# Two attentions and a Sinkhorn stage on one core: first products gated on their weights alone, the second attention's first rows begun inside the first one, a copy and two products moved

### What does this kernel compute?

```python
h = tok(x)                    # qkv, q = max over 4 strided tokens, softmax(q k^T) v, projection
h = h + attn(layernorm(h))    # qkv, softmax(q k^T) v, projection
h = h + ffn(layernorm(h))     # a second such attention, then 8 experts, the best 2 of each row
h = h + sinkhorn(layernorm(h))
#   K = exp(-C / 0.1), C = 1 - cosine(q, q); 10 iterations u = 1 / (K v), v = 1 / (K^T u)
#   T = u K v, divided by its maximum of the head, softmax, times v, projection
h = h + quantised_mlp(layernorm(h))
```

### What was edited?

- `loaded` is gone. TensorE waits for the first block's weights alone before its first product, for the masks of `f_ready` and `masks_ready` after the five pieces of tile 0; ScalarE for `f_ready`; VectorE for the weights before it copies the bias rows. The masks `pick` are waited for where they are first read, in the Sinkhorn block. GpSimd makes the masks in another order, `pick` last.
- The bias rows and the ones of "f" (`f_prepare`) are made by VectorE after unit 16 of the first attention. Rows 0 to 3 are normalised, turned and copied out beside the first attention's last units, and the first two value products and the three q/k products stand in the last pass of its loop, ahead of the last projection. Value products 2 and 3 and rows 4 to 7 follow it. The banks of PSUM that these use are changed.
- In the units with a q/k piece ScalarE's copy out of the piece is split, and the copy of the turned maximum stands after its first instruction instead of after its last.
- The gram products of the Sinkhorn block stand in slots 9 and 11 instead of 11 and 13.
- The loads and the splitting of the fourth expert on wait for the first attention's last projection instead of the first normalised row.

```diff
@@ -283,7 +283,7 @@
 
         def f_xturn_out(w):
             if w < 8:
-                return ps[1 - w // 4][0:HC, w % 4, 0:2 * P]
+                return ps[0][0:HC, (3, 3, 3, 3, 2, 2, 3, 3)[w], w % 2 * 2 * P:(w % 2 + 1) * 2 * P]
             return ps[0][0:HC, 1, 0:2 * P]
 
         def f_qk_bank(g):
@@ -294,7 +294,7 @@
             return 3 * (u // 4 + 1) + u % 4 if u >= 0 and u % 4 < 3 and u // 4 + 1 < U // 4 else None
 
         def f_v_out(w):
-            return ps[1][:, w, 0:C] if w < 4 else ps[0][:, 3, 0:C]
+            return ps[1][:, (1, 2, 0, 3)[w], 0:C] if w < 4 else ps[0][:, 3, 0:C]
 
 
 
@@ -465,14 +465,6 @@
         def group(g):
             return g if 0 <= g < L1_GROUPS else None
 
-        def loaded(eng):
-
-            eng.wait_ge(sem("tok_consts_loaded"), 80)
-            eng.wait_ge(sem("masks_ready"), 4)
-            eng.wait_ge(sem("pick_ready"), 3)
-            eng.wait_ge(sem("pads_ready"), 1)
-            eng.wait_ge(sem("f_ready"), 11)
-
         block = ctx.enter_context(nc.Block())
 
 
...
@@ -626,34 +618,33 @@
 
         @block.gpsimd
         def _(pool):
+            nc.gpsimd.memset(f_pick, 0.0).then_inc(sem("f_ready"), 1)
+            nc.gpsimd.memset(f_even, 0.0).then_inc(sem("f_ready"), 1)
+            nc.gpsimd.memset(f_zero, 0.0).then_inc(sem("f_ready"), 1)
+            nc.gpsimd.memset(identb[:, :], 0.0).then_inc(sem("mask_zero"), 1)
             nc.gpsimd.memset(ident[:, :], 0.0).then_inc(sem("mask_zero"), 1)
-            nc.gpsimd.memset(identb[:, :], 0.0).then_inc(sem("mask_zero"), 1)
             nc.gpsimd.memset(pick[:, :, :], 0.0).then_inc(sem("mask_zero"), 1)
+            pool.wait_ge(sem("f_ready"), 3)
+            pool.wait_ge(sem("mask_zero"), 3)
+            for r in range(4):
+                nc.gpsimd.memset(f_even[32 * r:32 * r + HD, :], 1.0).then_inc(sem("f_ready"), 1)
+                pool.wait_ge(sem("f_ready"), 4 + r)
...
@@ -770,9 +761,6 @@
 
         @block.tensor
         def _(pe):
...
             def f_turn_x(w):
                 pe.wait_ge(sem("f_xn"), w + 1)
+                if w == 0:
+                    pe.wait_ge(sem("tk_v"), 2 * B)
+                if w == 2:
+                    pe.wait_ge(sem("f_xT"), 2)
+                if w == 6:
+                    pe.wait_ge(sem("f_qkT"), 1)
                 for c in range(2):
                     last = nc.tensor.transpose(f_xturn_out(w)[:, c * P:(c + 1) * P],
                                                f_xn[w % 2][:, c * HC:(c + 1) * HC], ident[:, :])
@@ -910,7 +881,7 @@
 
                 block, j = g // 3, g % 3
                 if g < 3:
-                    pe.wait_ge(sem("f_xT"), 8)
+                    pe.wait_ge(sem("f_xT"), 4)
                 else:
                     pe.wait_ge(sem("f_xT"), 4 * block + 4)
                     pe.wait_ge(sem("f_v"), 4 * block + j)
@@ -922,6 +893,10 @@
 
             def f_v_product(w):
                 pe.wait_ge(sem("f_xT"), 4 * (w // 4) + 4)
+                if w == 2:
+                    pe.wait_ge(sem("tk_out"), B)
+                if w == 3:
+                    pe.wait_ge(sem("tk_on"), B)
                 if w > 3:
                     g = f_piece_of(w - V_AHEAD)
                     if g is None:
@@ -933,6 +908,42 @@
                     last = nc.tensor.matmul(f_v_out(w), f_xT[w // 4 % 2][:, c, w % 4 * P:(w % 4 + 1) * P],
                                             wv[:, c, 2 * C:3 * C], start=(c == 0), stop=(c == 1))
                 last.then_inc(sem("f_vmade"), 1)
+
+            pe.wait_ge(sem("tok_consts_loaded"), 80)
+            pe.wait_ge(sem("tk_ready"), 2)
+            for j in range(PIECES):
+                tk_piece(0, j)
+            pe.wait_ge(sem("f_ready"), 11)
+            pe.wait_ge(sem("masks_ready"), 4)
+            for u in range(-1, U + 1):
+                ahead = 0 <= u < U - 2
+                if u + 1 < U:
+                    tk_scores(u + 1)
+                if ahead:
+                    tk_piece(u // 2 + 1, 2 * (u % 2))
+                if u == U:
+                    pe.wait_ge(sem("consts_loaded"), 160)
+                    pe.wait_ge(sem("f_bias_rows"), 3)
+                    for w in range(2):
+                        f_v_product(w)
+                    for g in range(3):
+                        f_qk_piece(g)
+                if u > 0 and u % 2 == 0:
+                    tk_project(u // 2 - 1)
+                if u + 1 < U:
+                    tk_turn_max(u + 1)
+                if 0 <= u < U:
+                    tk_pv(u)
+                if U - 2 <= u < U:
+                    for w in range(2 * (u - U + 2), 2 * (u - U + 2) + 2):
+                        f_turn_x(w)
+                if ahead:
+                    tk_piece(u // 2 + 1, 2 * (u % 2) + 1)
+                if u + 1 < U:
+                    tk_turned_scores(u + 1)
+                if ahead and u % 2 == 1:
+                    tk_piece(u // 2 + 1, 4)
+
 
             def f_operands(u, k):
@@ -993,15 +1004,11 @@
                                             start=(c == 0), stop=(c == GROUPS - 1))
                 last.then_inc(sem("f_proj"), 1)
 
-            pe.wait_ge(sem("consts_loaded"), 160)
             pe.wait_ge(sem("f_pw"), 2 * 16 * (HEADS + 1))
-            pe.wait_ge(sem("f_bias_rows"), 3)
-            for w in range(8):
+            for w in range(2, 4):
+                f_v_product(w)
+            for w in range(4, 8):
                 f_turn_x(w)
-            for w in range(4):
-                f_v_product(w)
-            for g in range(3):
-                f_qk_piece(g)
             for u in range(-1, U + 1):
                 piece, ahead = f_piece_of(u), 0 <= u and u + V_AHEAD < U
@@ -1228,6 +1235,8 @@
                     pe.wait_ge(*after("t_exp", min(i + 6, B)))
                 if i > 0:
                     pe.wait_ge(*after("t_ku", 2 * i))
+                if i == 0:
+                    pe.wait_ge(sem("pick_ready"), 3)
                 for k in range(HEADS):
                     last = nc.tensor.matmul(ps[0][:, k // 4, (k % 4) * P:(k % 4 + 1) * P], pick[:, k, :],
                                             uT_parts[:, i % 2, :], start=True, stop=True)
@@ -1303,9 +1312,9 @@
                         if p == 11:
                             t_project(done)
                     if pre is not None:
+                        if p == 9:
+                            t_gram(2 * pre)
                         if p == 11:
-                            t_gram(2 * pre)
-                        if p == 13:
                             t_gram(2 * pre + 1)
             pe_turn_all(pe, "q")
 
...
@@ -1408,7 +1415,20 @@
                     nc.scalar.activation(f_pT[u % 2][:, r * TB:(r + 1) * TB], ps[1][:, r, :], ACT.Exp,
                                          scale=SCALE).then_inc(sem("tk_p"), 1)
 
+            def f_x_out(w):
+                act.wait_ge(sem("f_xturned"), w // 2 * 2 + 2 if w < 8 else w + 1)
+                to, at = f_xT[w // 4 % 2][0:HC, :, w % 4 * P:(w % 4 + 1) * P], f_xturn_out(w)
+                if w < B:
+                    nc.scalar.activation(to, at.rearrange("p (c n) -> p c n", c=2), ACT.Copy).then_inc(sem("f_xT"), 1)
+                    return
+                for c in range(2):
+                    last = nc.scalar.activation(to[:, c, :], at[:, c * P:(c + 1) * P], ACT.Identity,
+                                                bias=const("ln1_b")[:, c:c + 1], scale=const("ln1_g")[:, c:c + 1])
+                last.then_inc(sem("f_xT"), 1)
...
@@ -1423,28 +1443,32 @@
                     tk_k_out(u // 2 + 1)
                 if u + 1 < U:
...
-                    last = nc.scalar.activation(to[:, c, :], at[:, c * P:(c + 1) * P], ACT.Identity,
-                                                bias=const("ln1_b")[:, c:c + 1], scale=const("ln1_g")[:, c:c + 1])
-                last.then_inc(sem("f_xT"), 1)
-
-            def f_qk_out(g):
+                if U - 2 <= u < U:
+                    for w in range(2 * (u - U + 2), 2 * (u - U + 2) + 2):
+                        f_x_out(w)
+
+            def f_qk_begin(g):
                 block, j = g // 3, g % 3
                 act.wait_ge(sem("f_qk"), g + 1)
-                for rows, to, c in ((MAIN, MAIN, 0), (SIDE, SIDE_TO, 1)) if j < 2 else ((LAST, LAST, 1),):
-                    if j == 1:
-                        last = nc.scalar.activation(f_k[block % 2][to, c, :], f_qk_bank(g)[rows], ACT.Copy)
-                        continue
+                if j == 1:
+                    nc.scalar.activation(f_k[block % 2][MAIN, 0, :], f_qk_bank(g)[MAIN], ACT.Copy)
+                    return
+                rows = MAIN if j == 0 else LAST
+                nc.scalar.activation(f_q[block % 2][0][rows, j // 2, :], f_qk_bank(g)[rows], ACT.Identity,
+                                     bias=f_zero[rows], scale=f_even[rows])
+
+            def f_qk_end(g):
+                block, j = g // 3, g % 3
+                if j == 1:
```

(91 more changed lines are left out.)

### What does the profiler show before the change?

One profiled execution on the slowest core, in us unless ns is written; L12 is line 12 of the kernel. 1 busy time (PEld: TensorE's weight loads), 2 busy tenths in 40 slices (PEclk: granted clock), 3 DMA queues, 4 the chain that ended last, 5 costly groups with the idle time before them and its releaser, 6 DMA issues.

```text
span 1424.8 us, 41383 instructions
## 1 busy us (share of the span) xinstructions
PE 1084.4 (76%) x18016; PEld 855.1 (60%) x18016; DVE 816.6 (57%) x2088; ACT 498.2 (35%) x1062; POOL 239.3 (17%) x249
## 2 busy tenths in 40 slices
PE   5999999968999997636999706468988988853351
PEld 2666666645777776634777506367888888753130
DVE  3555555543676666442444337245777777646686
ACT  1444444434555552422444303311333232232130
POOL 3300000345000000071000071333333122000000
PEclk9999999987999998557999958659789798655565
DMA  7400000413000000131111120000000000000001
GB/s 240 124 24 24 24 24 24 113 51 99 4 2 2 2 1 2 50 120 51 51 52 54 41 80 4 1 3 4 4 4 4 4 4 4 3 1 1 0 0 44
DMA packets 33351, 47.83 MB, mean 34 GB/s; under 512 B 5187, under 2 KB 26134, under 8 KB 33046
## 3 DMA queue, kind: packets, MB, share of 16 engines
q1 hardware_dynamic: 30102, 38.89, 9.3%
q0 software_dynamic: 3072, 6.30, 1.5%
HBM read 32.76 MB, written 12.41 MB: 32 GB/s over the span
## 4 chain that ended last, share of the span: by engine, by line
PE 57%; DVE 17%; POOL 12%; ACT 9%; issue 3%; DMA 1%; POOLq 0%; ACTq 0%; DVEq 0%
PE ps L795 7%; PE ps L1211 7%; PE ps L1088 5%; PE ps L1113 4%; POOL big L726 3%; PE ps L800 3%; POOL big L730 3%; PE ps L919 3%; PE ps L970 3%; PE ps L816 2%; ACT big L1446 2%; PE ps L948 2%; POOL rows_dram L705 2%; PE ps L1259 2%; POOL big L713 2%
## 5 line engine op out<-in xcount | busy, mean ns | idle before, releaser
L1211 PE MATMUL ps<-big 128*128 128x32 bf16 x7680 | 218.1, 181 | 51.9 <-DVE big L2030 25.5
L1211 PEld LDWEIGHTS ps<-big 128*128 128x128 bf16 x7680 | 207.6, 99 | 63.6 <-DVE big L2030 29.6
L795 PE MATMUL ps<-big,consts 128*128 128x512 f32 x192 | 98.5, 639 | 14.0 <-DVE consts L1630 14.0
L1670 DVE TENSOR_REDUCE big<-ps 128x6 bf16<-128x1536 f32 x32 | 56.2, 1757 | 82.7 <-PE ps L816 82.7
L2018 DVE TENSOR_REDUCE big<-ps 128x24 f32<-128x48 f32 x160 | 32.8, 205 | 116.4 <-PE ps L1211 115.7
L726 POOL TENSOR_SCALAR_AFFINE_SELECT big<-big 128x1536 f32<-128x1536 f32 (+1 forms) x32 | 48.8, 1547 | 222.2 <-ACT big L1570 222.2
L1783 DVE TENSOR_REDUCE big<-ps 128x12 bf16<-128x1536 f32 x32 | 56.2, 1756 | 50.0 <-PE ps L948 50.0
L1570 ACT ACTIVATE big<-ps,neg_reg 128x1536 bf16<-128x1536 f32 (+1 forms) x32 | 47.5, 1536 | 96.2 <-PE ps L1196 96.2
L1088 PE MATMUL ps<-big 128*128 x390 | 71.3, 331 | 0.5 <-DVE big L1947 0.5
L1521 ACT ACTIVATE big<-ps 128x512 f32<-128x512 f32 x78 | 34.2, 488 | 106.0 <-PE ps L1088 106.0
L1584 ACT ACTIVATE big<-big 128x128 f32<-128x128 f32 x192 | 57.0, 388 | 38.7 <-DVE big L2059 38.7
(11 more groups left out here) (363 smaller groups left out, 2312.2 us busy)
## 6 DMA issues: line engine op xcount, KB each, us to landing
big<-x_dram SPq DMA_DIRECT2D x16, 384.0 KB, 3.3
rows_dram<-big SPq DMA_DIRECT2D x1, 3744.0 KB, 13.4
big<-rows_dram SPq DMA_DIRECT2D x39, 96.0 KB, 2.0
results_dram<-big SPq DMA_DIRECT2D x39, 96.0 KB, 1.6
big<-w_dram SPq DMA_DIRECT2D x12, 288.0 KB, 3.6
big<-w_dram SPq DMA_DIRECT2D x16, 192.0 KB, 3.8
consts<-packed_dram SPq DMA_DIRECT2D x1, 2443.0 KB, 11.5
big<-w_dram SPq DMA_DIRECT2D x4, 576.0 KB, 7.0
```

The source lines that it names most:

```text
L795: last = nc.tensor.matmul(o, qk_weights(w, c, j), xT[:, c, :], start=(c == 0), stop=(c == 1))
L1211: last = nc.tensor.matmul(sums_wide(g, k), kernel_part(i, part)[:, at:at + P], x, start=(part == 0), stop=(part == 1), skip_group_check=True)
L1670: nc.vector.tensor_reduce(f_mx[u % 2].rearrange("p (r n) -> p r n", r=GROUPS)[:, :, 0:2], ps[0][:, 0:3, :].rearrange("p r (a k) -> p r a k ...
```

### How fast was the old version?

| | value |
|---|---|
| median of 3 runs | 1428.75 us (1426.06 to 1431.24) |
| the profiled execution: its own time, its span | 1426.64 us, 1424.8 us |
| TensorE busy, mean granted clock of the core | 1084.4 us (76%), 0.83 |
| VectorE, ScalarE, GpSimd busy | 816.6, 498.2, 239.3 us |
| first product of TensorE begins | 13.99 us |
| first attention's last projection begins | 299.41 us |
| scores of unit 0 of "f" begin | 322.59 us |
| Sinkhorn's half iterations (L1211) | from 921.7 to 1256.9 us |

### Did it help?

Faster: a run takes 2.5% less time than it did.

| | before | after |
|---|---|---|
| median | 1428.85 us (1426.06 to 1431.24, 4 runs) | 1393.43 us (1390.13 to 1396.62, 4 runs) |
| ratio | | 0.9753, 95% interval 0.9719 to 0.9786 |
| the profiled execution: its time, its span | 1426.64 us, 1424.8 us | 1390.13 us, 1388.4 us |
| TensorE busy, mean granted clock | 1084.4 us, 0.83 | 1074.2 us, 0.838 |

A forecast was written before the change was run, and what follows sets the result against it. TensorE was taken to set the pace in both attentions, gaining where it stands still: 4.5 + 7.5 + 3 + 9 + 9 = 33 us, so 1395 us, 1382 to 1411 in 8 of 10 cases.

The forecast's parts named there:

- Start: Kernel start: with the masks out of the way, the weights' and first tile's landing come next; 4.5 us saved.
- Between the attentions: Last projection to scores of unit 0: the gap shrinks by about 10 us, 2.5 taken back inside the first attention; 7.5 us.
- 3 us of clock: Behind the gap between the attentions: clock of 0.50 in 330 to 335 us improves with less standing still; 3 us back.
- Maximum copy: Units with a piece, 352 to 570 us: nearly all of TensorE's 10.6 us wait for this copy goes; 9 us.
- Sinkhorn: Stages from 922 us: earlier grams remove TensorE's 10.1 us wait for GpSimd, then the half iterations' own chain binds; 9 us.
- The way to slower: 355 to 560 us: denser work lowers the clock from 0.98 to about 0.8, 43 us more, near 1438 us; slower 0.03.

### Why was the prediction right, and where one step was not?

The forecast was 1395 us, as a sum of five savings; 1393.43 us was measured. The main cause is that TensorE stands still less in three places, each shown by a run of its own. With the work between the attentions rearranged alone the kernel took 1416.46 us, with the maximum copy moved alone 1417.29, with the gram products two slots earlier alone 1416.88, each against 1427.08. With these three together and the start as before it took 1390.42 us against 1428.12. Less standing still is 26.2 us of the 36.4 by which the profiled execution shrank; the other 10.2 are the same products done in less time, at a somewhat higher granted clock (0.838 against 0.830 over the whole span). A part of that second share is a stretch of low clock that this execution of the kernel before had by itself, told below.

- **Start, forecast 4.5 us saved: the step that failed.** The step was that with the masks out of the way the landing of the weights and of the first tile comes next. The narrower waits alone measured a ratio of 1.0019 (0.9998 to 1.004), so no gain. At the head it was not the landing that came next: VectorE began its bias copies at 7.06 us without a wait, but they took 3.34 us instead of 1.51, so the first product came 3.5 us earlier and not 4.5. Behind it the third tile came next. Its x is issued at 41.6 us behind all weights, TensorE stood 3.05 us for it, and the clock went to 0.50 after the stand. With that one load issued at 22.6 us the same start gave 4.9 us. In the whole change that load was issued at 40.1 us, the wait was only 0.58 us, and 2.3 us of lead lasted to unit 30 of the first attention (279.69 against 281.95 us). By unit 0 of the next part it was gone. The same kernel with the old start was 2.2 us behind at unit 30 and 0.6 us ahead at unit 0; its clock was 1.00 from 290 to 300 us, where that of the whole change was 0.79 and then 0.52. Whether other executions lose the lead in the same place is not shown.
- **Between the attentions, forecast 7.5 us and 3 us of clock.** The rearrangement alone brought the scores of the next part some 9.8 us earlier. The gap shrank by 11.3 us, from 34.0 us (290.76 to 324.73, row maximum to row maximum) to 22.7 (292.23 to 314.94), where the forecast had 10. It began 1.5 us later instead of 2.5, and 0.6 of these stood already at unit 4, ahead of all that was moved; the two normalised rows ahead of the last row maximum took the other 0.9. The 3 us of clock were expected behind the gap and did not come there. They were read from one execution in which the four units after the gap took 35.9 us; two executions with that stretch unchanged took 31.7 and 31.8, and with the rearrangement it took 31.9. What the clock gave lay inside the gap, where it was 1.00 instead of 0.50 to 0.57: some 2 us at most, on the last projection and the first scores, and part of the 9.8. So the sum of the two terms, 10.5 us, met the measured 10.3, but not each term. In the whole change the scores began at 312.65 us. The forecast put them at about 312, though its own terms, 4.5 and 7.5 us off 322.59, give 310.6; the lead of the start that they count was not there.
- **Maximum copy, forecast 9 us.** 9.7 us alone. The wait of 12.5 us in 14 places between 310 and 570 us went, and new ones of 2.0 us came. The mechanism and the size were right.
- **Sinkhorn, forecast 9 us.** 9.8 us alone. The argument that the wait for GpSimd, and not the two half iterations by which the grams move, bounds the gain held: the stretch of the half iterations fell from 335.2 to 325.6 us, and after the first stage no wait of TensorE for GpSimd of over 1 us is left.
- **The way to slower**, a clock brought down from 0.98 to about 0.8 by the denser work, did not come: the granted clock was 1.00 from 345 to 430 us, and TensorE was busy 83.18 of those 85 us; from 430 to 545 us it was 0.97.

That the sum came within 2 us of the measured time is in part luck. The start gave nothing of its 4.5 us. The other terms, 28.5 us, were worth 30 us one by one and 38 us together. Where the 8 us between these two come from was not found.

### What carries over to other kernels?

Time saved at the head of a pipeline counts only if every later load keeps ahead too: look at the issue times of the loads for the next tiles, not only at the first product, and move the load with the work (here an x issued at 41.6 us took 3.5 us of lead). In a stage where two chains take turns, what an earlier start of the slower one can bring is bounded by the busy engine's wait for it (here 10.1 us), not by the distance by which it is moved. A stretch of low clock in one profiled execution is no ground for a term of a sum: compare the same stretch in another kernel that leaves it alone.

### What did the runs show of the hardware?

- Four copies of VectorE from one row to one row (192 floats and fewer) took 1.51 us beside short GpSimd work (memsets and an iota of 0.2 to 0.4 us) and 3.23 to 3.36 us beside three GpSimd selects of 1.7 us each (4.99 us for three); the longest single copy took 954 ns and 1598 ns. The Trainium skill ("SBUF — State Buffer", section "SBUF: two separate sides") says that VectorE, in its modes that use two ports, and GpSimd share a pair of ports under an exclusive lock held for a whole instruction, and that float32 copies within SBUF can run in such a mode. The traces agree in that the longest copy lasted about as long as one select. That the lock is the cause is not shown: no run took the selects away from beside the copies.
- After TensorE had stood for 3.05 us its next products ran at a granted clock of 0.50 (1.2 GHz) for about 5 us. From unit 3 to unit 4 of the first attention it took 14.4 us, and 8.35 us in the kernel before: a wait of 3 us cost some 6. After the wait of 0.58 us in the same place the clock stayed at 1.00.
- In the gap between the attentions, where TensorE was busy for 3.13 of the 10 us from 298 to 308 us, its clock was 0.50 to 0.57 from 298 to 313 us. With the work rearranged it was busy for 8.78 of the same 10 us, and the clock was 1.00.
- The same program showed a further low stretch (0.50 from 340 to 345 us) in one profiled execution and not in another, up to there identical one: 35.91 and 31.66 us for four units.
- A stretch that a kernel does not touch can differ by some 3 us from one profiled execution to the next: the half iterations took 335.0, 335.2 and 335.8 us in three kernels and 338.2 and 338.4 us in two others, with the same instructions.
